# A GRU scan followed by attention: three weight loads and the end of x issued from step 7 on

**Trace summary.** How to read it: one execution, slowest core, us unless ns; L and a number is a source line. 1 busy time by engine, 2 the same in 40 slices (tenths; PEclk the granted TensorE clock), 3 DMA queues, 4 the chain that set the end, 5 groups by cost and what they waited for, 6 DMA issues and landing times.

```text
span 162.6 us, 9185 instructions
## 1 busy us (share of the span) xinstructions
PE 126.3 (78%) x3928; PEld 97.9 (60%) x3928; DVE 116.0 (71%) x448; ACT 72.0 (44%) x263; POOL 49.7 (31%) x85
## 2 busy tenths in 40 slices
PE   5987655588878768687787878779999768997862
PEld 2446544487757556576665767568888546765631
DVE  2154629757888888888888887847743819999971
ACT  0302312124334232333433333029999999789420
POOL 6600009971280741302213024400043222443111
PEclk9999999779999999999999999999999987999999
DMA  1998970001000011000110001270000000011111
GB/s 30 263 235 178 216 159 6 4 6 43 21 2 0 2 32 33 0 2 0 30 37 0 0 0 31 60 238 0 2 0 0 4 0 4 15 53 36 46 55 65
DMA packets 13260, 7.76 MB, mean 48 GB/s; under 512 B 9912, under 2 KB 12216, under 8 KB 13240
## 3 DMA queue, kind: packets, MB, share of 16 engines
q1 hardware_dynamic: 12824, 6.69, 16.9%
q10 hardware_dynamic: 416, 0.81, 1.9%
HBM read 5.39 MB, written 2.10 MB: 46 GB/s over the span
## 4 chain that ended last, share of the span: by engine, by line
DVE 48%; ACT 16%; issue 14%; PE 13%; DMA 4%; ACTq 2%; DVEq 1%
DVE u_sb L564 6%; ACT vblk L410 6%; DVE H L567 5%; DVE bank L559 4%; DMA Whh<-in_L_cond_W_hh_dram 4%; ACT n_sb L387 4%; DVE rh L557 4%; DVE X L501 4%; DVE y L515 3%; PE bank L686 3%; DVE y L512 3%; PE psS L686 3%; DVE sm L626 3%; DVE mx L622 2%; DVE xT L492 2%
## 5 line engine op out<-in xcount | busy, mean ns | idle before, releaser
L379 ACT ACTIVATE r_sb<-bank 128x64 f32<-128x64 f32 x32 | 7.1, 223 | 48.6 <-PE bank L686 48.6
L686 PE MATMUL bank<-Whh,hT 128*32 128x64 f32 x512 | 14.1, 227 | 16.2 <-DVE hT L570 14.6
L686 PE MATMUL psS<-Wih,xT 128*32 128x64 f32 x1024 | 21.2, 222 | 4.0 <-issue 4.0
L686 PEld LDWEIGHTS bank<-Whh,hT 128*32 128x32 f32 x512 | 9.0, 111 | 20.2 <-DVE hT L570 19.1
L686 PE MATMUL psS<-Whh,hT 128*32 128x64 f32 x1024 | 20.9, 223 | 0.0
L686 PEld LDWEIGHTS psS<-Wih,xT 128*32 128x32 f32 x1024 | 17.4, 112 | 4.4 <-issue 4.4
L324 POOL TENSOR_TENSOR rms<-ms,half 128x4 f32<-128x4 f32 x8 | 8.2, 1027 | 37.7 <-DVE ms L505 37.7
L686 PEld LDWEIGHTS psS<-Whh,hT 128*32 128x32 f32 x1024 | 17.4, 113 | 0.0
L333 POOL TENSOR_TENSOR qkn<-qk,qkr 128x512 f32<-128x512 f32 x8 | 8.4, 1058 | 25.9 <-ACT qkr L403 20.9
L686 PE MATMUL bank<-Wih,xT 128*32 128x64 f32 x512 | 14.2, 228 | 1.0 <-issue 0.9
L564 DVE SCALAR_TENSOR_TENSOR u_sb<-z_sb,n_sb 128x64 f32<-128x64 f32 x32 | 10.9, 342 | 4.8 <-ACT n_sb L387 4.3
(11 more groups left out here) (113 smaller groups left out, 288.6 us busy)
## 6 DMA issues: line engine op xcount, KB each, us to landing
x_scratch<-X SPq DMA_DIRECT2D x16, 64.0 KB, 1.8
x1tok<-x_scratch SPq DMA_DIRECT2D x1, 1024.0 KB, 5.3
out_dram<-fin SPq DMA_DIRECT2D x8, 128.0 KB, 1.7
Wih<-in_L_cond_W_ih_dram SPq DMA_DIRECT2D x4, 192.0 KB, 3.9
Whh<-in_L_cond_W_hh_dram ACTq DMA_DIRECT2D x4, 192.0 KB, 5.7
Wqkv<-in_L_cond_W_qkv_dram SPq DMA_DIRECT2D x4, 192.0 KB, 4.6
X<-in_x_dram SPq DMA_DIRECT2D x4, 176.0 KB, 4.6
Wemb<-in_L_cond_W_emb_dram SPq DMA_DIRECT2D x4, 128.0 KB
```

The source lines that it names most:

```text
L686: last = pe.matmul(ps[32 * j:32 * j + 32, :, :], stationary, moving[:, :, C * j:C * j + C], start=start, stop=stop, skip_group_check=True)
```

**Starting point.**

| what | value |
|---|---|
| time, median of 3 runs | 164.33 us (164.17 to 165.03) |
| profiled execution | 164.44 us, span 162.6 us |
| busy: TensorE, VectorE, ScalarE, GpSimd | 126.3, 116.0, 72.0, 49.7 us |
| SyncE issues x's third part | from 11.66 us, 4.97 us for four transfers of 176 KB |
| SyncE issues Wqkv | from 16.67 us, 1.93 us for four transfers of 192 KB |
| Wqkv, median from issue to landing | 4.6 us |
| DMA share at 10 to 15, 15 to 20, 20 to 25, 25 to 30 us | 1.05, 0.93, 0.70, 0.02 |
| granted clock (share of 2.4 GHz) at 25 to 30, 30 to 35, 35 to 40 us | 1.00, 0.66, 1.00 |
| end of the scan, start of the projections | about 100 us, 106.8 us |

**Computes.**

```python
def cell(h, x):                       # 32 steps, one after the other
    gi = x @ W_ih + b_ih
    gh = h @ W_hh + b_hh
    r = sigmoid(i_r + h_r); z = sigmoid(i_z + h_z)
    n = tanh(i_n + r * h_n)
    return (1 - z) * n + z * h

x = x + scan(cell, cond, x)           # x [32, 32, 256]
scale, shift = split(cond @ W_emb + b_emb)
xn = rms_norm(x, g_norm) * (1 + scale) + shift
q, k, v = heads(xn @ W_qkv)
q = rms_norm(q, g_q); k = rms_norm(k, g_k)
o = softmax(q @ k.T / 4) @ v
x = x + (o + o @ W_out)
```

**Patch.** SyncE now waits until VectorE has finished seven new states H (`v_h` at 7, so the H of step 6) before it issues the last part of x, W_qkv, W_out and the two head weights. The second part of x, issued early, holds steps 2 to 13 in place of 2 to 9, and the last part steps 14 to 31. Nothing else changes, neither what is computed nor the order of the transfers.

```diff
@@ -42,6 +42,7 @@
 LOOP_FROM, LOOP_STEPS = 3, 4
 LOOP_TURNS = (T - 1 - LOOP_FROM) // LOOP_STEPS
 WARM = 7
+LATE_FROM = 7
 BIAS_GROUPS = (0, 64, 96)
 BIAS_ROWS = 100
 FILL_0 = 2
@@ -201,7 +202,7 @@
         def quarter(j):
             return slice(32 * j, 32 * j + 32)
 
-        XCUT = [0, 2, 10, T]
+        XCUT = [0, 2, 14, T]
         block = ctx.enter_context(nc.Block())
 
         @block.sync
@@ -223,6 +224,7 @@
             for s in range(2):
                 sp.dma_start(bemb_jb[:, s, :],
                              b_emb.rearrange("(s j o c) -> s j o c", j=J, s=2, o=1)[s].broadcast_to([J, B, C])).then_inc(d_emb, 16)
+            sp.wait_ge(v_h, LATE_FROM)
             x_part(2)
             for j in range(J):
                 sp.dma_start(Wqkv[quarter(j), :, :], rows_T(w_qkv)[j]).then_inc(d_qkv, 16)
```

**After the run.** Change in run time: +8.8%.

The changed kernel takes 179.53 us (178.13 to 179.97, 6 runs) against 164.25 us (164.12 to 165.44, 6 runs): a ratio of 1.0877 with a 95% interval of 1.082 to 1.0934 (the two medians alone, divided, give 1.093). It is 15.3 us slower. Single executions of one and the same kernel can take over 1.5% longer at a lower granted clock; the ratios go by the shorter ones, the medians by all. The forecast was 173.1 us with a range of 170.3 to 176.0. The profiled execution took 179.59 us and its span is 177.8 us against 162.6.

A forecast was written before the change was run, and what follows sets the result against it. The first part was taken as a chain through TensorE, ScalarE and VectorE, held from step 7 by GpSimd's rms. 164.3 + 8.2 (later first norm) + 0.6 (lower clock) = 173.1 us, range 170.3 to 176.0.

The forecast's parts named there:

- The direction and the mechanism: Slower, chance 0.97: SyncE issues x and Wqkv only after step 6, GpSimd's rms follows, first norm 8.2 us later.
- The gain ahead of the wait: Steps 3 to 6: delays removed, 6.4 us in all, so step 6's H is there at 29.3 us, not 35.7.
- VectorE instructions slowed by the split: H, X and u_sb beside GpSimd's split in steps 3 to 6: 0.5, 1.2 and 1.6 us too much.
- the lower clock behind them: After the slowed H, X and u_sb, the 0.66 clock: 0.6 us comes back.
- the gap of 2.55 us: TensorE's stop amid matmuls in steps 3 to 6: instruction supply delayed by DMA traffic, expected gone; if it stays, 175.6 us.
- the longer second part of x: Early transfer of x: costs nothing, landed long before step 10; puts off Wemb by an estimated half microsecond.
- The issue and the landing: After step 6's H: SyncE issues x and Wqkv in about 3.9 us, then 4.6 us to landing, at 37.8 us.
- GpSimd's share: From the start of Wqkv's split through the vblk zeros to the end of rms: 9.0 us.
- The clock: TensorE idles during the wait for the first norm; the lower clock behind that costs an estimated 0.6 us more.

**Why the prediction had the cause right and the size wrong.**

The main cause: VectorE waits 15.4 us for the first rms before it can normalise, and the scan waits with it. GpSimd works in order, and ahead of that rms stands the split of W_qkv in its high and low part, while the change starts W_qkv's transfer only after step 6. From the end of step 6's H at 33.37 us it takes 9.93 us to issue x and W_qkv and land them, and 9.09 us to split, clear two blocks and compute rms. The normalisation starts at 52.43 us in place of 38.59, 13.84 of the 15.3 us lost. With GpSimd's split moved behind the second rms, all transfers still late, the kernel took 166.57 us in place of 179.53; with the transfers started three steps earlier it took 169.56 us, and the normalisation moved by 9.57 us, as much as the H that releases the transfers. With W_qkv alone issued at once again the wait was gone, and the executions took 164.17 to 168.87 us.

**The direction and the mechanism: right.** The forecast was slower, by a serial wait through SyncE, W_qkv, GpSimd's order and rms. The time of 173.1 us was 6.4 us too low, and the 179.53 us measured lie above the range of 170.3 to 176.0. The misses of its terms, in the order below, add up to that: 4.1, 1.4, 0.1 and 0.8 us.

**The gain ahead of the wait: the step that failed.** The forecast let step 6 end at 29.3 us, 6.4 us earlier than before; it ended at 33.37, 2.34 us earlier. This term alone is 4.1 of the 6.4 us. The forecast had added it up from three parts: VectorE instructions slowed by the split, the lower clock behind them, and a gap of TensorE. It had three errors, which the runs separate by where step 6's H ends (one trace of each; two traces of the same program up to there differ by 0.27 us):

| kernel | end of step 6's H | difference |
|---|---|---|
| before | 35.71 | |
| before, split moved later | 33.88 | -1.83 |
| late transfers, second part of x of 8 steps | 31.57 | -2.31 |
| late transfers, second part of x of 12 steps (the change) | 33.37 | +1.80 |

First, the slowed VectorE instructions were booked at 3.3 us, with 0.6 us for the clock behind them, but taking the split away brought 1.83. TensorE had a gap of 1.48 us of its own at 24.66 to 26.14 us, beneath the slowed X of VectorE, which in the chain lasts from 25.54 to 26.99. The chain of waits shows only the cause that ended last; with that one gone, the other holds the step. With the split moved, TensorE went on at 25.96 us, hardly sooner than at 26.14. In part the 1.83 us are small for another reason: the stretch of lower clock was not gone but had moved, from 0.66 at 30 to 35 us to 0.71 at 20 to 25 us. In the changed kernel the clock stayed at 1.00 up to step 6, and the gap, of 2.04 us ahead of the same matmuls, now stands in the chain:

```profile
23.68 2.04 issue
25.72 0.25 PE psS L688 x2
```

Second, the gap of 2.55 us was taken for instruction supply delayed by the DMA traffic, and was to vanish with it. The supply is borne out: the gaps end 1.2 to 1.7 us behind a 16 KB packet on the instruction queue, 28 times in seven traces, and lie 125 to 127 matmuls with as many weight loads apart. That they vanish with the traffic is not. Late transfers alone brought 2.31 us by step 6, near what was booked and in part by the clock just named, but the changed kernel still has gaps of 0.21, 2.04, 0.31 and 0.98 us. Traffic can make them longer and is not their only cause: with the transfers started beside steps 4 to 6, the last two were 1.40 and 2.02 us. The Trainium skill, in "Runtime: NRT & Kernel Launch", section "Instruction fetch mechanics", says that an engine's instructions are fetched by DMA in blocks of 16 KiB, 256 instructions, and that crossing a block is mostly hidden. The trace agrees with the blocks, as the instruction queue moved 0.20 MB in 12 packets and a gap follows some 250 to 254 instructions behind the last; hidden the crossing is not here, with 2.04 us in the chain. The profile does not name what ended a gap, so that it is the fetch rests on these times and distances.

Third, the longer second part of x was called free, since it lands long before step 10. It is read in time, but its 128 KB share the DMA engines with W_hh, whose first use came at 13.65 us in place of 12.47. By step 6 the difference between the traces is 1.80 us. Of that, 1.2 us is the later W_hh and most of the rest a gap of TensorE, 2.04 us in place of 1.21. Then 1.0 us is given back by a smaller last part: with the cut put back the normalisation came 0.8 us earlier, and the time of 178.68 us is too near to 179.53 to be told from it.

**The issue and the landing: 1.4 us too short.** SyncE's issue of x and W_qkv was booked at 3.9 us and the landing of W_qkv at 4.6; from the end of step 6's H to the start of the split it took 9.93 us. The first transfer of W_qkv held SyncE for 1.23 us, where the others took 0.43, and the last needed 5.58 us to land behind the x that had been issued just ahead. The 4.6 us of the profile before are a median of four, and what releases GpSimd is the last of the four, which took 6.1 us in that same trace: the last issue ended at 18.60 us, and the split started at 24.42.

**GpSimd's share: right.** From the start of the split to the end of the first rms 9.0 us were booked and 9.09 measured.

**The clock: right in kind, half in size.** TensorE idled 15.50 us, up to 54.25, and started again at a granted clock of 0.50, the 1.2 GHz level. From the first normalisation to the last H the changed kernel needed 1.09 us more, against 0.6 booked for the lower clock; another 0.27 us came behind the scan. How much of the 1.09 us is the clock was not tried alone; the H behind the wait started 2.81 and 3.04 us after one another in place of 2.42.

**What to carry to other kernels.**

Before a transfer is put off, follow its reader and everything that stands behind that reader in its engine's order; here the late data were needed at about 107 us, and an unrelated result, due at 38.6 us, was queued behind their preparation. When a delay is taken out of the chain of waits, look at what the other engines were waiting for in the same microseconds, since hidden gaps come to light and take part of the gain. Moving preparatory work on GpSimd to a later, denser stretch can cost more than it frees: with the split of W_qkv moved behind the second rms, all transfers at once, the kernel before went from 164.66 to 167.1 us (ratio 1.0185, interval 1.0127 to 1.0243).

**What the runs showed of the hardware.**

A VectorE instruction can be held for the length of a GpSimd subtraction beside it. In the kernel before with the split moved, two 128x64 instructions with two SBUF inputs took 1.85 and 1.80 us in place of about 0.23, each beside a 128x768 subtraction of 1.80 us, and from the first of them to the same instruction of the next step passed 5.97 us in place of 2.42. The Trainium skill, in "SBUF — State Buffer", section "SBUF: two separate sides", calls the port pair shared by the two engines an exclusive lock held for a whole instruction; these rows agree.

TensorE lost up to 2.04 us in one piece to a gap for which the profile names no releaser, at a fixed place of its program, with the DMA engines nearly idle (5 GB/s). In its first 33 us the changed kernel has 3.5 us of such gaps (0.21, 2.04, 0.31 and 0.98). Each ends 1.3 to 1.6 us after a packet of 16 KB on the instruction queue, and they recur every 125 to 127 matmuls with their weight loads. They stop with the first turn of the scan's loop over four steps: the instruction queue has no packet from 36.2 to 123.7 us, and the later turns have no such gap.
